# Neighbour stage of a graph convolution: negated sum with a running minimum, the copy of y on ScalarE, and another order of work

### Which function is being tuned?

```python
p = p / jnp.maximum(jnp.linalg.norm(p, axis=1, keepdims=True), 1e-12)
dist = _pairwise_distance(p)
_, nn_idx = jax.lax.top_k(-dist, 16)
nbr = pts[bidx, nn_idx]
logits = jax.nn.leaky_relu(cat @ W_att + b_att, negative_slope=0.1)
attn = jax.nn.softmax(logits, axis=2)
agg = jnp.sum(nbr * attn, axis=2)
y = jnp.concatenate([pts, agg], axis=-1) @ W_conv + b_conv
...
y = jax.nn.relu((y - mu) / jnp.sqrt(var + BN_EPS) * gamma + beta) + pts
```

### What was edited?

`mask` writes the negated sum and takes the running minimum, which is the negated largest value; the pass `negate_top` goes, and the exponential gets a scale of -1. `copy_y` moves from VectorE to ScalarE. VectorE does the `mask` of a tile one step later, behind the second half of the next tile's search and ahead of that tile's `merge`. GpSimd's two halves of `add_slope` get other starts: the first behind `bar` of the tile before, the second behind `ask_doubts`' result. TensorE and ScalarE have their lists in another order.

```diff
@@ add_slope (GpSimd)
                 if passed is not None:
-                    pool.wait_ge(masked_ready, passed.count(1, MASKED_FREE + 1))
+                    pool.wait_ge(barred, passed.count(1, 1))
                 width = POOL_COLS // 2
                 for k in range(2):
+                    if k == 1:
+                        pool.wait_ge(doubts_in, t.count(1, 1))
                     m = masked[:, t.ring, k * width:(k + 1) * width]
@@ body (TensorE)
                 if past:
                     turn(past, 0)
+                    turn(past, 1)
+                if tile(Y_LAG) and tile(Y_LAG).ends_group():
+                    convolve_1x1(tile(Y_LAG))
                 if here:
                     add_doubts(here)
                 if past:
-                    turn(past, 1)
+                    turn(past, 2)
+                if older:
+                    spread_inverse(older)
                 if coming:
                     score(coming, 1)
                 if past:
-                    turn(past, 2)
                     turn(past, 3)
-                if tile(Y_LAG) and tile(Y_LAG).ends_group():
-                    convolve_1x1(tile(Y_LAG))
+                if older:
+                    aggregate(older)
                 if past:
                     turn(past, 4)
-                if older:
-                    spread_inverse(older)
-                    aggregate(older)
@@ exponentiate (ScalarE)
-                act.wait_ge(top_ready, t.count(1, 1))
-                nc.scalar.activation(masked[:, t.ring, :], masked[:, t.ring, :], ACT.Exp, bias=minus_top[:, t.ring:t.ring + 1],
+                act.wait_ge(masked_ready, t.count(1, MASKED_FREE + 1))
+                nc.scalar.activation(masked[:, t.ring, :], masked[:, t.ring, :], ACT.Exp, bias=minus_top[:, t.ring:t.ring + 1], scale=-1.0,
                                      accum_out=total[:, t.ring:t.ring + 1]).then_inc(exp_ready, 1)
+
+            def copy_y(t):
+                act.wait_ge(y_made, t.groups(FEAT_FREE + 1))
+                act.wait_ge(y_stored[t.group_par], t.same_group_par(16, 16))
+                width = t.group_at()[1]
+                nc.scalar.activation(y_sb[Y0:Y0 + C, t.group_par, 0:width], ps[Y0:Y0 + C, Y_BANK:Y_BANK + width], ACT.Copy).then_inc(y_in, 1)
@@ body (ScalarE)
                 if older:
                     copy_turned(older, 6)
+                if tile(COPY_LAG) and tile(COPY_LAG).ends_group():
+                    copy_y(tile(COPY_LAG))
                 if coming:
                     copy_scores(coming, 0, tile(1))
                 if past:
                     copy_turned(past, 0, tile(5))
-                    copy_turned(past, 1)
                 if coming:
                     if coming.c == 0:
                         begin_batch(coming)
                     rise(coming, tile(RING - 1))
                 if past:
-                    copy_turned(past, 2)
+                    copy_turned(past, 1)
+                if older:
+                    copy_inverse(older, tile(SUM_LAG + 1))
                 if coming:
                     copy_scores(coming, 1, None)
                 if past:
+                    copy_turned(past, 2)
                     copy_turned(past, 3)
-                if older:
-                    copy_inverse(older, tile(SUM_LAG + 1))
                 if tile(1):
                     exponentiate(tile(1))
@@ bar, mask (VectorE)
-                return step(nc.vector.scalar_tensor_tensor(high, high, bound[:, 0:1], shares[:, t.half, POOL_COLS:N],
-                                                           ALU.subtract, ALU.min))
-
-            def mask(n, t):
+                nc.vector.scalar_tensor_tensor(high, high, bound[:, 0:1], shares[:, t.half, POOL_COLS:N],
+                                               ALU.subtract, ALU.min).then_inc(barred, 1)
+
+            def mask(t):
 
                 gate(dve, logits_ready, t.count(2, 2), dve_passed)
-                dve.wait_ge(chain, n)
+                gate(dve, barred, t.count(1, 1), dve_passed)
                 m = masked[:, t.ring, :]
-                nc.vector.tensor_tensor_reduce(m, m, scores[:, t.par, :], 1.0, NEVER, ALU.add, ALU.max, top[:, 0:1]).then_inc(masked_ready, 1)
-
-            def negate_top(t):
-                dve.wait_ge(masked_ready, t.count(1, MASKED_FREE + 1))
-                nc.vector.tensor_scalar(minus_top[:, t.ring:t.ring + 1], top[:], -1.0, None, ALU.mult).then_inc(top_ready, 1)
+                nc.vector.tensor_tensor_reduce(m, m, scores[:, t.par, :], -1.0, -NEVER, ALU.add, ALU.min,
+                                               minus_top[:, t.ring:t.ring + 1]).then_inc(masked_ready, 1)
@@ body (VectorE)
                 if here:
-                    merge(here, search(here, 1))
+                    n = search(here, 1)
+                if tile(1):
+                    mask(tile(1))
+                if here:
+                    merge(here, n)
                 if tile(NORM_LAG):
                     normalise(tile(NORM_LAG))
-                if tile(1):
-                    negate_top(tile(1))
-                if tile(COPY_LAG) and tile(COPY_LAG).ends_group():
-                    copy_y(tile(COPY_LAG))
                 if tile(3):
                     invert_total(tile(3))
                 if here:
@@
                 if here:
                     settle_doubts(here)
-                    mask(bar(here), here)
+                    bar(here)
```

More of the change, by code:

```diff
@@ L664, in attend @@
         turned_sb = enter(nc.sbuf_tensor("turned_sb", [P, 2, TILES, P], FP32))
-        top = enter(nc.sbuf_tensor("top", [P, 1], FP32))
         minus_top = enter(nc.sbuf_tensor("minus_top", [P, RING], FP32))
@@ L709, in attend @@
         doubts_in = enter(nc.semaphore("a_doubts_in"))
+        barred = enter(nc.semaphore("a_barred"))
         masked_ready = enter(nc.semaphore("a_masked"))
@@ L713, in attend @@
         inverse_in = enter(nc.semaphore("a_inverse_in"))
-        top_ready = enter(nc.semaphore("a_top"))
         exp_ready = enter(nc.semaphore("a_exp"))
@@ L1109, in normalise @@
                                         ALU.mult).then_inc(agg_ready, 1)
[L1111 to L1115, removed]
             def merge(t, n):
```

### What does the profiler show before the change?

How to read it: one execution, slowest core, us unless ns; L and a number is a source line. 1 busy time by engine, 2 the same in 40 slices (tenths; PEclk the granted TensorE clock), 3 DMA queues, 4 the chain that set the end, 5 groups by cost and what they waited for, 6 DMA issues and landing times. The chain is left out here.

```text
span 12947.2 us, 304970 instructions
## 1 busy us (share of the span) xinstructions
PE 9126.0 (70%) x105146; PEld 5952.5 (46%) x105146; DVE 11081.8 (86%) x24921; ACT 10096.9 (78%) x11352; POOL 2951.5 (23%) x1648
## 2 busy tenths in 40 slices
PE   2775577777777777777777777777777777767765
PEld 2664344444444444444444444444444444444443
DVE  1001599999999999999999999999999999999997
ACT  2332488888888888888888888888888888878876
POOL 0000022222222222222222222222222222222221
PEclk9887788888887888888888888888888788878877
DMA  9666700000000000000000000000000000000003
GB/s 145 166 169 177 229 3 15 16 15 16 15 16 15 16 15 16 15 4 16 15 16 15 15 15 15 15 15 15 15 15 3 15 15 16 15 15 15 15 3 122
DMA packets 267458, 479.24 MB, mean 37 GB/s; under 512 B 196964, under 2 KB 197348, under 8 KB 248356
## 3 DMA queue, kind: packets, MB, share of 16 engines
q1 hardware_dynamic: 261348, 407.82, 13.4%
q0 software_dynamic: 4608, 51.38, 1.1%
HBM read 353.59 MB, written 105.50 MB: 35 GB/s over the span
## 5 line engine op out<-in xcount | busy, mean ns | idle before, releaser
L819 POOL TENSOR_TENSOR masked<-masked,shares_a 128x784 f32<-128x784 f32 x1600 | 2930.9, 1854 | 8335.2 <-DVE top L1091 8305.1
L870 PE MATMUL psum<-ident_a,masked 128*128 128x128 f32 (+1 forms) x20000 | 3600.4, 317 | 872.7 <-ACT turned_sb L983 788.0
L983 ACT ACTIVATE turned_sb<-psum 128x512 f32<-128x512 f32 (+1 forms) x5600 | 3040.3, 555 | 1461.6 <-PE psum L870 1443.9
L870 PEld LDWEIGHTS psum<-ident_a,masked 128*128 128x128 f32 (+1 forms) x20000 | 2518.3, 160 | 2497.7 <-issue 2410.6
L1052 DVE MAX8 found<-scores 128x8 f32<-128x224 f32 x11200 | 3435.0, 376 | 115.6 <-ACT scores L962 83.1
L1091 DVE CUSTOM_DVE_ANT_0 masked<-masked,scores 128x3136 f32<-128x3136 f32 x800 | 2740.2, 3425 | 27.5
L889 PE MATMUL psum<-turned_sb,rows 128*32 128x128 f32 (+1 forms) x40000 | 2024.2, 342 | 769.3 <-ACT inverse_sb L970 769.3
L962 ACT ACTIVATE scores<-psum 128x1568 f32<-128x1568 f32 x1600 | 2354.6, 1472 | 176.3 <-DVE top L1091 144.9
L974 ACT ACTIVATE masked<-masked,minus_top 128x3136 f32<-128x3136 f32 x800 | 2348.0, 2935 | 0.0
L954 ACT ACTIVATE masked<-shares_a,own 128x3136 f32<-128x3136 f32 x800 | 2322.7, 2903 | 1.0
L889 PEld LDWEIGHTS psum<-turned_sb,rows 128*32 128x32 f32 (+1 forms) x40000 | 1555.1, 137 | 1136.9 <-issue 1136.9
(11 more groups left out here) (135 smaller groups left out, 5714.9 us busy)
## 6 DMA issues: line engine op xcount, KB each, us to landing
w_in<-in_L_conv_weight_dram SPq DMA_DIRECT2D x784, 144.0 KB, 2.8
points<-unit SPq DMA_DIRECT2D x128, 392.0 KB
shares_a<-share SPq DMA_DIRECT2D x32, 1568.0 KB
windows<-xg SPq DMA_DIRECT2D x42, 928.0 KB, 11.6
xg<-padded SPq DMA_DIRECT2D x32, 406.0 KB, 18.7
table<-table_sb SPq DMA_DIRECT2D x32, 404.2 KB
rows<-table SPq DMA_DIRECT2D x32, 396.0 KB
x_in<-in_x_dram POOLq DMA_DIRECT2D x8, 1568.0 KB, 13.1
```

The lines of the kernel that those rows point to most:

```text
L819: nc.gpsimd.tensor_tensor(m, m, shares[:, t.half, k * width:(k + 1) * width], ALU.add).then_inc(logits_ready, 1)
L870: last = nc.tensor.transpose(ps[0:width, bank + u * P:bank + (u + 1) * P], masked[:, t.ring, j * P:j * P + width], ident[:])
L983: nc.scalar.activation(turned_sb[0:high, t.par, g * GROUP:g * GROUP + width // P, :].rearrange("p a b -> p (a b)"), ps[0:high, bank:bank + ...
```

### What were the times without the change?

| | before |
|---|---|
| time, median of 3 (lowest to highest) | 12935.22 us (12917.63 to 12935.37) |
| the profiled execution: time, span | 12949.0 us, 12947.2 us |
| VectorE busy, whole span | 11081.8 us (86%) |
| ScalarE busy | 10096.9 us (78%) |
| TensorE matmuls busy | 9126.0 us (70%) |
| GpSimd busy | 2951.5 us (23%) |
| `mask`, L1091, VectorE, mean of 800 | 3425 ns |
| one part of `search`, L1052, VectorE, mean of 11200 | 376 ns |
| `bar`, L1082 and L1083, VectorE, means of 800 | 1016 ns and 1842 ns |
| `rise`, L954, and `exponentiate`, L974, ScalarE, means of 800 | 2903 ns and 2935 ns |
| one `copy_turned`, L983, ScalarE, mean | 555 ns |

### What was expected?

The prediction took VectorE to set the pace in the neighbour stage. Savings of 0.7 us for each tile, less 0.15 us given back, left 0.55 us times 800, or 440 us: 12,495 us, range 12,340 to 12,790 us.

### Faster or slower?

Faster: a run takes 3.7% less time than it did.

| | before | after |
|---|---|---|
| time, median (lowest to highest) | 12932.31 us (12917.63 to 12935.37) | 12443.26 us (12432.89 to 12461.62) |
| ratio, after to before | | 0.9625, 95% interval 0.961 to 0.9639 |
| the profiled execution, span | 12947.2 us | 12436.6 us |
| VectorE busy, idle (span less busy) | 11081.8 us, 1865.4 us | 10381.0 us, 2055.6 us |
| ScalarE busy | 10096.9 us | 10217.9 us |

The kernel became 3.75% faster, 489 us, or 0.61 us for each of the 800 tiles. VectorE's busy time fell by 700.8 us and its idle time rose by 190.2 us, which together is the 510.6 us between the two profiled spans.

The account below looks back on a forecast made before the run.

Parts of the forecast that it names:

- GpSimd holds the 128x2 operation: VectorE, neighbour stage: an operation held until GpSimd's additions end should take 0.22 us, saving 0.51 us for each tile.
- The copy of y: VectorE: this copy, 23.2 us in 143 tiles, leaves for ScalarE, saving 0.16 us for each tile.
- The negation: VectorE: removing this 0.144 us pass mostly lengthens the wait for TensorE's doubts; counted as 0.05 us saved for each tile.
- A new loop through ScalarE: Scores' buffer freed only behind the mask: 12.9 us through ScalarE, search and mask before handovers; 0.15 us lost for each tile.
- The sum: Whole kernel: savings of 0.7 us less 0.15 us leave 0.55 us for each of 800 tiles, or 440 us.
- the split's 410 us: VectorE: time expected from splitting GpSimd's additions alone, 0.51 us in each of 800 tiles, to about 12,525 us.

### Why was the prediction right, and where its sum was wrong?

The measured 489 us have two main causes of about equal weight. One is that a VectorE operation is no longer held by GpSimd's additions: with nothing but the wait added that splits the two additions (the second starts behind the doubts' result), the kernel before went from 12922.75 to 12662.09 us, 261 us less. The other is the new order of the lists: with the three lists, and with them the mask and GpSimd's first addition, in the old places and all else of the change kept, the kernel took 12706.45 us (ratio 0.9821, not 0.9625), about 250 us more. The two passes that left VectorE are worth what the order makes of them. In the old order they bring nothing beyond the split (0.9821 with them gone, 0.98 with the split alone; the intervals overlap). In the new order the copy of y is worth about 100 us and the negation nothing. So the single figures must not be added up.

- *GpSimd holds the 128x2 operation, and 0.51 us for each tile goes.* Right. The group fell from 583.5 to 176.7 us over the span, 406.8 us or 0.51 us for each tile. That GpSimd is what holds it was shown both ways: with the split alone it took 221 ns, and with the additions put back to back beside the merge it took 1.10 us and its twin 1.77 us, each to the end of one addition, and the kernel 14208.07 us. But 407 us less of busy time did not make the kernel 407 us faster: alone it brought 261 us, as VectorE's wait for the scores rose from 83.1 to 214.5 us. The Trainium skill, "SBUF — State Buffer", section "Who interferes with whom", says that a VectorE instruction with two SBUF inputs contends with a GpSimd instruction that reads SBUF, and one with a single input outside the 2-port modes does not. The traces agree: the `scalar_tensor_tensor` was held, and MAX8 ran beside GpSimd at 0.28 us.
- *The copy of y, 0.16 us for each tile, 130 us.* Nearly right: with it back on VectorE the kernel took 12552.91 us, about 100 us more.
- *The negation, 0.05 us for each tile, because VectorE then waits for the doubts.* Right in part, and a little high: with the negation back the ratio was 0.9619 against 0.9625, so it is worth nothing that can be measured. The wait for the doubts was 33 us shorter with it (326.7, not 359.7 us), and of its 115.4 us only 52.6 showed as busy time, as it overlaps its neighbours. But I booked the growth of that wait for the negation alone, 0.1 us for each tile. Over the span it went from 151.8 to 359.7 us, 0.26 us for each tile. A part of it is what left VectorE: in the old order the wait was 173.8 us with both passes in place and 283.1 us without them. The rest came with the new order, in which TensorE has the 1x1 convolution ahead of the doubts in about every fourth tile: in these 221 tiles VectorE waited 0.76 us on average, in the others 0.33 us.
- *A new loop through ScalarE (mask, copies and `rise`, second copy of scores, search, mask), for which I gave back 0.15 us in each tile.* The loop exists, and it closes often: VectorE waited ahead of the second half of the search, where the loop ends, 406 times, 82.6 us in all, or 0.10 us for each tile. That is less than I booked, but of its size. What failed is that this was all I expected of the new order. I took it for a cost alone, and it was a gain. It did away with waits that the old order has: ahead of the first half of the search, VectorE waited 59.0 us for scores in the kernel before, 190.4 us with the split alone and 318.5 us with the whole change in the old order; in the new order the trace shows no such wait. And it packs VectorE's instructions closer, by 105.9 us of busy time (10486.9 to 10381.0), 0.13 us for each tile. Against that stand the loop's 82.6 us and 77 us more of waiting for the doubts (283.1 to 359.7). The sum took all busy time that leaves VectorE for time gained but for the loop; in the old order that would have been wrong by 149 us in the largest term alone, as the split's 410 us came out as 261.

So 0.55 us for each tile was forecast and 0.61 measured, and that the two are so near is partly luck. VectorE is busy 0.88 us less for each tile: 0.51 for the operation that was held, 0.17 for the copy of y, 0.07 for the negation, 0.13 for the closer packing. It waits 0.29 us more, 0.26 for the doubts and 0.03 for scores. The sum had 0.17 us too little for the doubts and nothing for the packing or for the waits that the order removes, and these misses largely cancel.

What stays open is which of the three lists carries how much of the order's gain; they were only put back together. That the old order's waits for scores come from TensorE's late and slow aggregate is read from the traces, where 338 of its 800 aggregates took over 3 us and VectorE then waited 0.76 us on average, against 0.15 us behind the 260 that took under 2 us; no run changed that alone. The order without the split was only tried with the additions behind the mask, where the new order is what brings the merge beside them.

### What carries over to other kernels?

A tiny instruction with an odd mean (729 ns where its twin of the same shape takes 221) is worth a look at what else ends when it ends: here a GpSimd instruction, and putting that beside single-input work freed 0.51 us in each tile without removing anything. When the engine that sets the pace gets faster, the ones that feed it may need another order too: here a third of the gain turned into waits without it (of 410 us that VectorE was relieved of, 261 came out as time). A short pass just ahead of a round trip to another engine can be nearly free, and then its removal brings nothing: so it was with the negation of 0.144 us. The copy of 0.68 us in the same place was not free; taking it away brought about 100 us.

### What did the runs show that was not expected?

- The hold is by the instruction, not by the burst. With GpSimd's two additions back to back beside the merge, one held VectorE operation got through between them (it ended at 6012.39 us, the first addition at 6012.37), and the next was held again for 1.77 us.
- The mean granted TensorE clock fell as the kernel got faster (0.838, 0.832 with the split alone, 0.806 after), and the mean of a 32x392 matmul rose from 633 to 679 ns, while that of an aggregate's matmul fell from 342 to 310 ns: which work runs at the lower of the clock's two levels (1.2 and 2.4 GHz) changed with the order. It cannot be only that TensorE is busier: in the kernel with the additions beside the merge the clock was lowest, 0.754, with TensorE's busy share at 67%. No run here explains it.
- A wait between two neighbouring VectorE instructions cost 0.19 us by way of a separate semaphore, whose wait is followed by an increment, and 0.03 us by way of the chained one (149.1 and 27.4 us in 800 tiles). Which part of the separate way costs this, no run shows.
